# GpSimd splits four weight chunks, and choices, tables and filling are reordered at the front of a mixture-of-experts layer

### What does this kernel compute?

```python
def ffn(h, router_w, gate_w, up_w, down_w, shared_gate_w, shared_up_w, shared_down_w):
    flat = h.reshape(-1, 256)                                  # 2048 tokens
    probs = softmax(flat @ router_w.T)                         # 16 experts
    topk_w, topk_idx = top_k(probs, 2); topk_w /= sum(topk_w)
    shared = silu(flat @ shared_gate_w) * (flat @ shared_up_w) @ shared_down_w
    xs = flat[tokens sorted by expert]
    dn = ragged_dot(silu(ragged_dot(xs, gate_w)) * ragged_dot(xs, up_w), down_w)
    return shared + zeros.at[sorted tokens].add(weight * dn)

x = x + 0.5 * ffn(layernorm(x))
x = x + attention(layernorm(x))      # 16 heads of 128, 4-bit codes times scales
x = x + 0.5 * ffn(layernorm(x))
```

### What does the change do?

GpSimd makes both parts of the first four weight chunks, ahead of its scatters, and counts them in a semaphore of their own; ScalarE and VectorE begin with chunk 4. Whoever waited for a number of split chunks waits for both semaphores. On ScalarE the splits of the front stand behind the fourth group's normalization and transposition. On VectorE the fourth group's choice, the counts and the tables come ahead of most splits and of the shared expert's low parts; TensorE does the logits of the third and fourth group ahead of the shared expert's products. The filling is issued before the last group's eight scatters instead of between its fourth and fifth.

```diff
--- before.py
+++ after.py
@@ -51,6 +51,7 @@
 SH_CHUNKS = W_SH // CH
 NCHUNK = SH_CHUNKS + NE
 STAGES = 4
+POOL_CHUNKS = 4
 
 RESULTS = 3
 
@@ -102,6 +103,12 @@
         eng.wait_ge(sem, value)
 
 
+def chunks_split(eng, s, n):
+
+    wait(eng, s["w_pool"], min(n, POOL_CHUNKS))
+    wait(eng, s["w_lo"], n - POOL_CHUNKS)
+
+
 class Carver:
     def __init__(self, tensor, start=0):
         self.t, self.at = tensor, start
@@ -135,7 +142,7 @@
 
 
 SEMAPHORES = (
-    "cst_in rw_in rw tri b_in bo_in bo bias w_hi w_lo e_in dv av pool_steps "
+    "cst_in rw_in rw tri b_in bo_in bo bias w_hi w_lo w_phi w_pool e_in dv av pool_steps "
     "pre_in pre_mul pre_out "
     "rstd0 rstda rstd1 ve0 vea ve1 lnact xn_act0 xn_acta xn_act1 xn_dve0 xn_dvea xn_dve1 xn_pool1 "
     "xt0 xta xt1 xt_hi0 xt_hia xt_hi1 xt_lo0 xt_loa xt_lo1 "
@@ -423,7 +430,7 @@
                      .rearrange("(p t) d -> p t d", p=P)).then_inc(m.x_in[q], 16)
 
     def chunk(c):
-        wait(sp, s["w_lo"], c - STAGES + 1)
+        chunks_split(sp, s, c - STAGES + 1)
         sp.dma_start(m.stg[c % STAGES], t["ffn_w"][:, c * CH:(c + 1) * CH]).then_inc(m.staged[c % STAGES], 16)
 
     x_load(0)
@@ -518,7 +525,7 @@
     for c in range(3, NCHUNK):
         chunk(c)
     tile_loads(0)
-    sp.wait_ge(s["w_lo"], SH_CHUNKS)
+    chunks_split(sp, s, SH_CHUNKS)
     sp.dma_start(m.sh_dram, m.sh_words).then_inc(s["sh_out"], 16)
     for n in range(4, 3 * HG):
         part(n)
@@ -624,12 +631,15 @@
             pool.sem_inc(s["there"], 1)
         pool.wait_ge(s["gpos"], TOPK * B * f + TOPK * (b + 1))
 
+    for c in range(POOL_CHUNKS):
+        hi, lo = chunk_place(m, c)
+        pool.wait_ge(m.staged[c % STAGES], 16)
+        nc.gpsimd.tensor_copy(hi, m.stg[c % STAGES]).then_inc(s["w_phi"], 1)
+        pool.wait_ge(s["w_phi"], c + 1)
+        nc.gpsimd.tensor_tensor(lo, m.stg[c % STAGES], hi.bitcast(F32), ALU.subtract).then_inc(s["w_pool"], 1)
+
     pool.wait_ge(s["cst_in"], 32)
     for q in range(QB):
-        pool.wait_ge(s["xn_act0"], QB * (q + 1) - 2)
-        pool.wait_ge(s["xn_dve0"], 2)
-        pool.wait_ge(s["pos0"], q + 1)
-        to_experts(0, q, 0)
         if q == QB - 1:
 
             pool.wait_ge(s["behind"], 1)
@@ -637,6 +647,10 @@
             nc.gpsimd.indirect_dma_start(
                 out=m.xs_words, out_offset=bass.IndirectOffsetOnAxis(ap=m.fill[:, 0:1], axis=0),
                 in_=m.any_rows, in_offset=None).then_inc(s["fill0"], 16)
+        pool.wait_ge(s["xn_act0"], QB * (q + 1) - 2)
+        pool.wait_ge(s["xn_dve0"], 2)
+        pool.wait_ge(s["pos0"], q + 1)
+        to_experts(0, q, 0)
         to_experts(0, q, 1)
 
     st = Steps(pool, s["pool_steps"])
@@ -866,7 +880,7 @@
         nc.scalar.activation(m.xT[:, 0, kt, q * S:(q + 1) * S], bank[bk][:], ACT.Copy).then_inc(s[f"xt_hi{ph}"], 1)
 
     rows_of = lambda q: m.rows[:, QB * q:QB * q + QB, :]
-    split = iter(range(NCHUNK))
+    split = iter(range(POOL_CHUNKS, NCHUNK))
 
     def split_hi(count):
         for _, c in zip(range(count), split):
@@ -933,18 +947,18 @@
     normalize(0, 1, rows_of(1), range(QB))
     xt_his(0, 1, 0)
     rstd(0, 2)
-    split_hi(3)
     normalize(0, 2, rows_of(2), range(QB))
     xt_his(0, 2, 0)
     rstd(0, 3)
+    split_hi(1)
     normalize(0, 3, rows_of(3), range(QB))
-    split_hi(3)
+    xt_his(0, 3, 0)
+    split_hi(4)
     shared(0, 0)
+    split_hi(2)
+    shared(0, 1)
     split_hi(1)
     shared_hi(0, 0)
-    xt_his(0, 3, 0)
-    split_hi(3)
-    shared(0, 1)
     split_hi(2)
     shared_hi(0, 1)
     split_hi(2)
@@ -1160,12 +1174,12 @@
         v_.tensor_tensor(part[:, 1], bank[bk][:], part[:, 0].bitcast(F32), ALU.subtract)\
             .then_inc(s[f"xt_lo{ph}"], 1)
 
-    split = iter(range(NCHUNK))
+    split = iter(range(POOL_CHUNKS, NCHUNK))
 
     def split_lo(count):
         for _, c in zip(range(count), split):
             hi, lo = chunk_place(m, c)
-            dve.wait_ge(s["w_hi"], c + 1)
+            dve.wait_ge(s["w_hi"], c - POOL_CHUNKS + 1)
             v_.tensor_tensor(lo, m.stg[c % STAGES], hi.bitcast(F32), ALU.subtract).then_inc(s["w_lo"], 1)
 
     iota = m.iota.unsqueeze(1).unsqueeze(1).broadcast_to([P, TOPK, QB, NE])
@@ -1421,7 +1435,6 @@
     positions(0, 0, K0)
     xt_los("0", 1, 0)
     rstd("0", 2)
-    split_lo(3)
     choose(0, 1, L0)
     dve.wait_ge(m.x_in[3], 16)
     statistics("0", 3)
@@ -1429,25 +1442,27 @@
     positions(0, 1, K0)
     xt_los("0", 2, 0)
     rstd("0", 3)
-    split_lo(3)
+    split_lo(1)
     choose(0, 2, L0)
-    shared_mul(0, 0)
-    split_lo(1)
-    shared_lo(0, 0)
     positions(0, 2, K0)
     xt_los("0", 3, 0)
+    split_lo(1)
+    choose(0, 3, L0)
     split_lo(3)
-    choose(0, 3, L0)
-    shared_mul(0, 1)
-    split_lo(2)
-    shared_lo(0, 1)
+    shared_mul(0, 0)
     positions(0, 3, K0)
-    split_lo(2)
     counted(0, CNT)
     behind()
     tables(0)
+    split_lo(2)
+    shared_mul(0, 1)
+    split_lo(1)
+    tables_row(0)
+    shared_lo(0, 0)
+    split_lo(2)
+    shared_lo(0, 1)
+    split_lo(4)
     shared_add(0, 0)
-    tables_row(0)
     split_lo(NCHUNK)
     shifts()
     needs(0, CNT)
@@ -1776,7 +1791,7 @@
                 b = p % 2
                 es = [expert(2 * p + j) for j in range(2)]
                 if f == 0:
-                    pe.wait_ge(s["w_lo"], NCHUNK)
+                    chunks_split(pe, s, NCHUNK)
                 elif p == 0:
                     pe.wait_ge(s["e_in"], 16 * NE)
                 pe.wait_ge(s["r_xlo"], NPAIR * f + p + 1)
@@ -1840,18 +1855,18 @@
     first_logits(1)
     first(2)
     first_ranks(1)
-    pe.wait_ge(s["w_lo"], SH_CHUNKS)
-    gate_up(0, 0)
     first_logits(2)
     first(3)
     first_ranks(2)
-    gate_up(0, 1)
     first_logits(3)
+    chunks_split(pe, s, SH_CHUNKS)
+    gate_up(0, 0)
     first_ranks(3)
     pe.wait_ge(s["l_read0"], QB)
     counts(0, CNT)
+    gate_up(0, 1)
+    tables_row(0)
     down(0, 0)
-    tables_row(0)
     word = tile_words(0)
 
     pe.wait_ge(s["x_add"], 2 * EARLY[0])
```

### What does the profiler show before the change?

The page is one execution under the profiler, slowest core; times in us unless marked ns, Lnnn a source line. Parts: engine busy times, 40 slices in busy tenths (PEclk is TensorE's granted clock), DMA queues, the critical chain, the costliest instruction groups (busy, mean ns, idle before and its releaser), DMA issues. The chain is left out here.

```text
span 1084.0 us, 18943 instructions
## 1 busy us (share of the span) xinstructions
PE 990.7 (91%) x5314; PEld 841.5 (78%) x5314; DVE 800.8 (74%) x1679; ACT 679.3 (63%) x1485; POOL 627.5 (58%) x915
## 2 busy tenths in 40 slices
PE   5659998898989999999999999999998989887996
PEld 4559987676777888888888788888887777677995
DVE  7866576778776877877777787777777786657656
ACT  4635645666666777777677676777766665443661
POOL 2740358775335787757688576687735356843154
PEclk9779999898989999999999999999999999998999
DMA  9967653676666988899998999998964447895755
GB/s 315 316 215 230 205 181 80 134 189 138 140 143 147 229 188 193 203 246 238 229 232 226 255 279 237 246 232 218 242 127 78 79 79 165 216 378 174 234 172 170
DMA packets 331797, 216.64 MB, mean 200 GB/s; under 512 B 274352, under 2 KB 315952, under 8 KB 330160
## 3 DMA queue, kind: packets, MB, share of 16 engines
q1 hardware_dynamic: 325104, 191.31, 69.4%
q0 software_dynamic: 6288, 18.88, 5.5%
q10 hardware_dynamic: 304, 5.24, 1.4%
HBM read 108.96 MB, written 80.48 MB: 175 GB/s over the span
## 5 line engine op out<-in xcount | busy, mean ns | idle before, releaser
L677 POOL CAST R<-turned 128x512 fp32r<-128x512 f16 x512 | 290.4, 620 | 252.0 <-DMA turned<-work 189.1
L1672 PE MATMUL bank<-R 128*128 128x512 f32 (+2 forms) x1056 | 395.7, 375 | 34.9 <-DVE R L1326 9.4
L1673 PE MATMUL bank<-R 128*128 128x512 f32 (+2 forms) x1056 | 382.0, 362 | 0.0
L1674 PE MATMUL bank<-R 128*128 128x512 f32 (+2 forms) x1056 | 381.3, 361 | 0.0
L1672 PEld LDWEIGHTS bank<-R 128*128 128x128 f32 x1056 | 205.2, 194 | 77.6 <-DVE R L1479 12.9
L1674 PEld LDWEIGHTS bank<-R 128*128 128x128 f32 x1056 | 205.4, 194 | 29.2
L1673 PEld LDWEIGHTS bank<-R 128*128 128x128 f32 x1056 | 205.9, 195 | 27.1
L1485 DVE SCALAR_TENSOR_TENSOR R<-bank,bias,R 128x512 fp32r<-128x512 f32 x192 | 143.6, 749 | 100.8 <-ACT R L1006 61.4
L986 ACT ACTIVATE bank<-bank,soft 128x512 f32<-128x512 f32 x256 | 169.9, 665 | 62.4 <-DVE soft L1492 62.4
L1492 DVE TENSOR_REDUCE soft<-bank 128x1 f32<-128x512 f32 x256 | 168.6, 686 | 30.4 <-PE bank L1674 30.2
L1506 DVE SCALAR_TENSOR_TENSOR work<-bank,soft,work 128x512 f16<-128x512 f32 x256 | 185.0, 741 | 1.2 <-ACT work L999 0.8
(11 more groups left out here) (158 smaller groups left out, 1373.9 us busy)
## 6 DMA issues: line engine op xcount, KB each, us to landing
xs_dram<-in_empty SPq DMA_DIRECT2D x64, 544.0 KB, 5.7
work<-in_parts SPq DMA_DIRECT2D x64, 256.0 KB, 3.8
work<-in_ffn_w SPq DMA_DIRECT2D x34, 384.0 KB, 4.8
work<-xs_dram SPq DMA_DIRECT2D x96, 128.0 KB, 2.7
y_tiles<-work SPq DMA_DIRECT2D x48, 256.0 KB, 2.8
w_dram<-work SPq DMA_DIRECT2D x16, 768.0 KB, 4.7
R<-w_dram SPq DMA_DIRECT2D x16, 768.0 KB, 11.0
y_tiles<-in_empty ACTq DMA_DIRECT2D x2, 2176.0 KB, 13.5
```

The costliest lines, as they stand in the source:

```text
L677: nc.gpsimd.tensor_copy(whole_into(m, l, kb), whole_block(m, u, l, kb)).then_inc(s["cast_pool"], 1)
L1672: nc.tensor.matmul(out, ah, bh, start=(i == 0 and first), stop=False)
L1673: nc.tensor.matmul(out, ah, bl, start=False, stop=False)
L1674: last = nc.tensor.matmul(out, al, bh, start=False, stop=(i == n - 1))
```

### How fast was the old version?

| | us |
|---|---|
| median of 3 runs | 1080.77 |
| lowest, highest | 1078.14, 1085.71 |
| profiled execution, its own time | 1085.82 |
| its span in the profile | 1084.0 |
| TensorE busy | 990.7 (91%) |
| VectorE busy | 800.8 (74%) |
| ScalarE busy | 679.3 (63%) |
| GpSimd busy | 627.5 (58%) |

### What did the forecast say?

The prediction took the first FFN's front, the first 75 us, as what counts, with TensorE nearly gapless after it. The earlier filling's gain gave 1080.8 - 4 = 1077 us, range 1069 to 1085 us; within 1%: 0.90.

### Faster or slower?

Run time went up by 0.95%.

The changed kernel takes 1093.73 us (median of 10 runs, 1090.21 to 1097.16), the kernel before beside it 1084.19 us (1078.14 to 1088.11): a ratio of 1.0095, 95% interval 1.0069 to 1.0120. It is slower by nearly 1%. The profiled executions span 1084.0 us before and 1096.0 us after.

The account below looks back on a forecast made before the run.

Parts of the forecast that it names:

- The scatters come 0 to 4 us later, less 1 to 2 us.: First FFN's front: four GpSimd splits, 10.7 us together, delay scatters 0 to 4 us; fewer VectorE splits give back 1 to 2.
- whether chunk 3 lands by 17 us: Front: GpSimd's four splits fit before the first scatter at 20.4 us only if chunk 3 lands by about 17.
- the strongest way to the other side: Chunk 3 lands late among blank rows, scatters start 6 us later, filling hits first loads; 4 us lost, 1085 us.
- The table is ready some 5 us earlier.: Front: choosing and tables ahead of splits ready the table of tile places some 5 us earlier, alone winning about 0.6 us.
- The first load stays near 59.6 us.: First tile load, released by the first 24 scatters and the table, stays near 59.6 us, within 2 us.
- The gain is in the filling, about 4 us.: Filling issued near 56 us instead of 63.1 drains earlier, sparing pairs 2 to 4 of tiles: about 4 us less.
- the 5 forecast: First expert tiles: the 9.1 us between pairs shortened to about 5 by the earlier filling.
- whatever is won ahead of the tiles stays won: Past 75 us TensorE is busy nearly without a gap, so a microsecond won before the expert tiles should stay won.
- the collision that the prediction named on the other side: With scatters starting 6 us later, the filling collides with the first tile loads too; nothing won, some 4 us lost.

### Why was the prediction wrong?

**The main cause.** GpSimd ran its work in order, and the change puts four weight splits ahead of its scatters. The fourth chunk landed only at 31.3 us, so GpSimd idled 13.5 us with 32 scatters behind it; the first went out at 34.2 us instead of 20.4, the first tile load at 69.7 instead of 59.6, and the last tiles and the attention came 8.3 us later. With this wait taken away in three ways (no chunk, or three chunks, split on GpSimd; or the blank rows stored later, so that chunk 3 was there at 21.3 us) the kernel went from 1093.7 us to 1089.5, 1090.4 and 1090.0, so about 4 of the 9.5 us lost came back.

**The second cause, under the first.** All three stayed 0.5 to 0.6% above the kernel before, some 5 us. There the put-off splits are the bound: choices, tables and shared products were moved ahead of them on VectorE, the last split ended at 73.7 us instead of 61.8 (without splits on GpSimd), 3.2 us of counting follow it, and only then does VectorE make the low part of the first tiles. VectorE was not busy all that time: for 7.6 of the 16 us ahead of that split's end it waited for ScalarE's high parts, most of it in one wait of 5.1 us, while ScalarE waited 5.4 us for a chunk. A chunk's load waits for a split to free its buffer, so the loads were put off as well, and those beside the filling took 8.4 to 8.7 us instead of about 4. With three splits put back at their old place in that kernel and nothing else changed, the last split ended 3.3 us earlier and the kernel took 1085.9 us instead of 1089.5. How much of this cause is VectorE's own work and how much the loads' meeting with the filling stays open, as no run had put-off splits without that meeting. The two causes lie side by side, so their shares (about 4 and 5 us) hold for taking away the first one first. Splits on GpSimd in the old order of VectorE and ScalarE weren't run.

**"The scatters come 0 to 4 us later, less 1 to 2 us."** This is the step that failed: it was 13.8 us. The prediction asked the right question, whether chunk 3 lands by 17 us, and named its late landing as the strongest way to the other side, but took 6 us for it and put the likeliest case at about 2. The profile before held the answer: chunk 3's own load, issued there at 13.19 us, took 16.8 us and landed near 30 us, and the chunk loads issued while the 5.1 MB of blank rows were out took a median of 12.7 us, against 4.7 over all of the front. The DMA issue at 13.2 us, and the DMA queues of 10 to 32 us, both before:

```profile
work<-in_ffn_w SPq DMA_DIRECT2D x1, 384.0 KB, 16.8
```

```profile
q10 hardware_dynamic: 298, 5.24, 68.4%
q1 hardware_dynamic: 795, 1.54, 19.9%
...
y_tiles<-in_empty ACTq DMA_DIRECT2D x2, 2176.0 KB, 13.5
work<-in_ffn_w SPq DMA_DIRECT2D x4, 384.0 KB, 12.7
```

The blank rows' queue (q10) held 68.4% of the rings, the chunk loads' queue 19.9%. "DMA: Bandwidth & Descriptors" of the Trainium skill, section "Queues, rings and completion order", says that a DMA engine takes turns between queues by whole packets; by that a load shares the rings with a big store of another queue and does not pass it, and the trace agrees: 68.4% against 19.9%, and 10 us off chunk 3's landing once the stores were moved.

**"The table is ready some 5 us earlier."** Not in the changed kernel: its first part was copied out at 58.6 us, before at 58.1. Without splits on GpSimd it came at 53.9 us, 4.2 us earlier, so the count of the reordering was about right. GpSimd's splits took that back, in part by holding VectorE up, as the timeline of the changed kernel shows:

```profile
13.30 1.82 POOL L639 TENSOR_TENSOR R<-work,R 128x768 fp32r<-128x768 f32 x1
13.47 1.66 DVE L1148 SCALAR_TENSOR_TENSOR rstd<-mv,rstd 128x4 f32<-128x4 f32 x1
...
16.04 1.79 DVE L1430 COPY tab<-cst 128x49 f32<-128x49 f32 x1
```

Instructions of 0.16 and 0.18 us lasted until GpSimd's subtraction ended. "GPSIMD Engine Reference" of the Trainium skill, section "1. Specifications", says that GpSimd shares its SBUF interfaces with VectorE; the trace agrees with these 1.66 and 1.79 us. Chunk 3's load hung on such an instruction and was issued at 16.1 us instead of 13.2.

**"The first load stays near 59.6 us."** It followed the scatters to 69.7 us. And where the scatters were early again (no splits on GpSimd) it still came at 69.2 us: the chunk loads stand ahead of the tile loads in SyncE's queue, and each waits for a buffer that a late split frees. The prediction gave no price to the splits put off, neither as loads in the queue nor as work on VectorE ahead of the first tiles; that whole cause was missing from its rivals. With the last six chunk loads left out of that kernel, the tile load came 12.6 us earlier, at 56.6 us, and nothing was won (1091.7 us against 1089.5), as VectorE still ended its last split at 73.0 us. So it is not the tile loads' place in the queue that counts, but when VectorE is through with the splits.

**"The gain is in the filling, about 4 us."** The mechanism was right at the tiles, and the size at the end was not. Moved alone in the kernel before, the earlier filling made the first pair 1.4 us later and the third 2.3 us earlier, so they were 5.4 us apart instead of 9.1, close to the 5 forecast. It brought the sixth pair 3.6 us forward (79.5 us instead of 83.1), the last pair 1.35 us, and the whole kernel nothing: 1084.5 against 1083.3 us, ratio 0.9998 (0.9971 to 1.0024). The assumption that failed is that whatever is won ahead of the tiles stays won. With a loss it differed from case to case: of 3.3 us between two of the reordered kernels at the first expert product, 3.1 were left at the last pair, and of the 13.7 between the changed kernel and the one before, 8.3. What took the gain is not shown: in 86 to 108 us TensorE idled 3.4 us instead of 1.0, and ScalarE waited 7.9 us instead of 7.0 for the stores of finished tiles, and no run separated the two. In the changed kernel itself the filling, behind the late scatters, went out at 67.4 us and not near 56, only 2.3 us ahead of the first tile load, and the collision that the prediction named on the other side is in the trace: the rows of that load reached TensorE 7.2 us after its issue, before 3.8. The first and third pair lay 6.5 us apart there.

### What carries over to other kernels?

An engine that runs in order inherits the latest landing of everything put ahead of it: before giving idle time on it to new work, read when that work's input lands under the traffic of that stretch, and place the work behind what others wait for. Work that is put off isn't free because its result is needed late: follow what it releases (buffers, loads, the queue behind those loads) and what stands behind it on its own engine. When a suspected cause is taken away and only part of the time comes back, look for the next bound in the same trace before crediting the rest to the same cause.

### What did the runs show of the hardware?

A 384 KB load that took 3.2 to 5 us in quieter stretches took 15 to 17 us beside 5.1 MB of stores issued by another engine, and 8.1 to 9.6 us beside the indirect DMAs of the filling and the last scatters. VectorE instructions on 4 or 49 elements per partition, 0.16 and 0.18 us long, took 1.66 and 1.79 us beside a GpSimd subtraction of 128x768 with two SBUF inputs. An indirect scatter that GpSimd issues in 0.96 us took 4.36 us once, in the kernel before, beside four subtractions of VectorE that lasted 3.54 us.
